# A routed expert layer on one core: the first group of slots passes the expert stage alone, and the casts of the next weights go behind it

### What is the reference?

```python
inputs_tokens = x_flat[used_tokens] * mask_flat[:, None]
inputs_tokens = inputs_tokens.reshape(capacity, e, h)
inputs_weights = jnp.take_along_axis(topk_flat, sorted_idx, axis=0)
hmid = jnp.einsum('ceh,ehi->cei', inputs_tokens, experts_inter)
hmid = jax.nn.relu(hmid)
out = jnp.einsum('cei,eih->ceh', hmid, experts_out)
out = out * inputs_weights[:, :, None]
combined = jnp.zeros((T, h), dtype=x.dtype).at[used_tokens].add(out.reshape(-1, h))
```

### What does the change do?

The loops over groups are written out as functions, and the first steps are put in another order. Before, TensorE did: turn 0, turn 1, up 0, centre the weights of expert 1, turn 2, up 1, down 0, turn 3, up 2, turn back 0, down 1. After, it does: turn 0, up 0, turn 1, up 1, down 0, turn back 0, centre, turn 2, turn 3, up 2, down 1, and from there as before. ScalarE and VectorE follow in that order. On TensorE:

```diff
-            for i in range(-1, ALL_GROUPS + 2):
-                t, m, y = i + 1, i - 1, i - 2
...
+            turn_rows(0)
+            up(0)
+            turn_rows(1)
+            up(1)
+            down(0)
+            turn_back(0)
+            centre_wi(1)
+            for i in range(2, ALL_GROUPS + 2):
+                if i == 2:
+                    turn_rows(2)
+                if i + 1 < ALL_GROUPS:
+                    turn_rows(i + 1)
+                if i < ALL_GROUPS:
+                    up(i)
+                    if i % GROUPS == 0 and i // GROUPS + 1 < EXPERTS:
+                        centre_wi(i // GROUPS + 1)
+                if i > 2:
+                    turn_back(i - 2)
+                if i - 1 < ALL_GROUPS:
+                    down(i - 1)
```

On ScalarE:

```diff
-            for i in range(-1, ALL_GROUPS + 2):
-                t, y = i + 1, i - 2
...
+            high_rows(0)
+            hidden(0)
+            high_rows(1)
+            hidden(1)
+            out_rows(0)
+            gated(0)
+            high_part(1, 0)
+            high_rows(2)
+            high_part(1, 1)
+            for i in range(2, ALL_GROUPS + 2):
+                if i > 2:
+                    out_rows(i - 2)
+                if i + 1 < ALL_GROUPS:
+                    high_rows(i + 1)
+                if i < ALL_GROUPS:
+                    hidden(i)
+                if i > 2:
+                    gated(i - 2)
+                if i < ALL_GROUPS and i % GROUPS < 2 and i // GROUPS + 1 < EXPERTS:
+                    high_part(i // GROUPS + 1, i % GROUPS)
```

On VectorE:

```diff
-            for i in range(-1, ALL_GROUPS):
-                t = i + 1
...
+            low_rows(0)
+            low_hidden(0)
+            low_rows(1)
+            gates_of(0)
+            low_hidden(1)
+            low_part(1, 0)
+            low_part(1, 1)
+            low_rows(2)
+            for i in range(2, ALL_GROUPS):
+                if i + 1 < ALL_GROUPS:
+                    low_rows(i + 1)
+                    if (i + 1) % GROUPS == 1:
+                        gates_of((i + 1) // GROUPS)
+                low_hidden(i)
+                if i % GROUPS < 2 and i // GROUPS + 1 < EXPERTS:
+                    low_part(i // GROUPS + 1, i % GROUPS)
```

More of the change, by code:

```diff
@@ new lines, in out_rows, with high_rows, hidden @@
+            def out_rows(y):
+                after(act, down_done, y)
+                after(act, y_turned, y - 2)
+                act.copy(yt[:, y % 2, :], ps3[:, 512 * (y % 2):512 * (y % 2) + PG]).then_inc(yt_made, 1)
+            def high_rows(t):
+                after(act, group_turned, t)
+                after(act, up_done, t - 2)
+                act.copy(xgt_hi[:, t % 2, :], turned(t)).then_inc(xgt_high, 1)
+            def hidden(i):
+                after(act, up_done, i)
+                after(act, down_done, i - 2)
+                act.activation(hid_hi[:, i % 2, :], [ps0, ps1][i % 2][:, :], ACT.Relu).then_inc(hid_high, 1)
@@ new lines, in gated @@
+            def gated(y):
+                e = y // GROUPS
+                if y % GROUPS == 0:
+                    after(act, gates_made, e)
+                    if e >= 2:
+                        act.wait_ge(rows_added[e % 2], 16 * SLOT_TILES * (e // 2))
+                after(act, y_turned, y)
+                for q in range(PAIR):
+                    j = y % GROUPS * PAIR + q
+                    ins = act.activation(y_sb[:, e % 2, j, :],
+                                         ps3[:, 512 * (y % 2) + PG + P * q:512 * (y % 2) + PG + P * (q + 1)],
+                                         ACT.Copy, scale=gate[:, e % 2, j:j + 1])
+                ins.then_inc(y_made, 1)
@@ new lines, in low_rows, with gates_of @@
+            def low_rows(t):
+                after(dve, xgt_high, t)
+                dve.tensor_tensor(xgt_lo[:, t % 2, :], turned(t), xgt_hi[:, t % 2, :].bitcast(F32),
+                                  ALU.subtract).then_inc(xgt_low, 1)
+            def gates_of(e):
+                par = e % 2
+                dve.wait_ge(xg_loaded[par], 16 * (e // 2 + 1))
+                if e >= 2:
+                    after(dve, y_made, (e - 2) * GROUPS + GROUPS - 1)
+                dve.tensor_copy(gate[:, par, :], xg[:, par, :, ROW_GATE + e])
+                if e == 0:
+                    order.wait("filled")
+                dve.copy_predicated(token[:, e, :], filled[:, e, :],
+                                    xg[:, par, :, ROW_TOKEN].bitcast(I32)).then_inc(gates_made, 1)
@@ new lines, in low_hidden @@
+            def low_hidden(i):
+                after(dve, hid_high, i)
+                after(dve, down_done, i - 2)
+                dve.scalar_tensor_tensor(hid_lo[:, i % 2, :], [ps0, ps1][i % 2][:, :], 0.0,
+                                         hid_hi[:, i % 2, :].bitcast(F32), ALU.max,
+                                         ALU.subtract).then_inc(hid_low, 1)
+            low_rows(0)
[3 more added lines that the diff above has]
+            low_hidden(1)
@@ new lines, in turn_rows @@
+            def turn_rows(t):
+                e, g = t // GROUPS, t % GROUPS
+                if g < 2:
+                    pe.wait_ge((xg_begun, xg_loaded)[g][e % 2], 16 * (e // 2 + 1))
+                if g == 3 and e + 1 < EXPERTS:
+                    after(pe, weights_low, 2 * (e + 1))
+                else:
+                    after(pe, xgt_low, t - 1 if g == 2 else t - 2)
+                for q in range(PAIR):
+                    ins = pe.transpose(turned(t)[:, P * q:P * (q + 1)],
+                                       xg[:, e % 2, g * PAIR + q, 0:D], ident[:, :])
+                ins.then_inc(group_turned, 1)
@@ new lines, in up @@
+            def up(i):
+                e, par = i // GROUPS, i // GROUPS % 2
+                if i % GROUPS == 0:
+                    after(pe, weights_low, 2 * e + 1)
+                after(pe, xgt_low, i)
+                after(pe, hid_low, i - 2)
+                for k in range(IT):
+                    bank = [ps0, ps1][i % 2][:, PG * k:PG * (k + 1)]
+                    w_hi, w_lo = (w[:, par, P * k:P * (k + 1)] for w in (wi_hi, wi_lo))
+                    pe.matmul(bank, w_hi, xgt_hi[:, i % 2, :], start=True, stop=False)
+                    pe.matmul(bank, w_hi, xgt_lo[:, i % 2, :], start=False, stop=False)
+                    ins = pe.matmul(bank, w_lo, xgt_hi[:, i % 2, :], start=False, stop=True)
+                ins.then_inc(up_done, 1)
@@ new lines, in turn_back, with down @@
+            def turn_back(y):
+                after(pe, yt_made, y)
+                after(pe, y_made, y - 2)
+                for q in range(PAIR):
+                    ins = pe.transpose(ps3[:, 512 * (y % 2) + PG + P * q:512 * (y % 2) + PG + P * (q + 1)],
+                                       yt[:, y % 2, P * q:P * (q + 1)], ident[:, :])
+                ins.then_inc(y_turned, 1)
+            def down(m):
+                par = m // GROUPS % 2
+                after(pe, hid_low, m)
+                after(pe, y_made, m - 2)
+                bank = ps3[:, 512 * (m % 2):512 * (m % 2) + PG]
+                for k in range(IT):
+                    h_hi, h_lo = (h[:, m % 2, PG * k:PG * (k + 1)] for h in (hid_hi, hid_lo))
+                    w_hi, w_lo = (w[:, par, D * k:D * (k + 1)] for w in (wo_hi, wo_lo))
+                    pe.matmul(bank, w_hi, h_hi, start=(k == 0), stop=False)
+                    pe.matmul(bank, w_hi, h_lo, start=False, stop=False)
+                    ins = pe.matmul(bank, w_lo, h_hi, start=False, stop=(k == IT - 1))
+                ins.then_inc(down_done, 1)
```

### Where does the old version spend its time?

How to read it: one execution, slowest core, us unless ns; L and a number is a source line. 1 busy time by engine, 2 the same in 40 slices (tenths; PEclk the granted TensorE clock), 3 DMA queues, 4 the chain that set the end, 5 groups by cost and what they waited for, 6 DMA issues and landing times. The chain is left out here.

```text
span 388.8 us, 6734 instructions
## 1 busy us (share of the span) xinstructions
PE 282.0 (73%) x2204; PEld 239.8 (62%) x2204; DVE 227.4 (58%) x881; ACT 204.2 (53%) x427; POOL 224.5 (58%) x198
## 2 busy tenths in 40 slices
PE   0577878787977878776349999999999969880000
PEld 0445656565656656454239999999998969870000
DVE  1448899979797979785816555555654534420000
ACT  1445668565657576643216677666776646451000
POOL 7000000677777777777601865868586868768681
PEclk9969999989898989896559999999999998987555
DMA  7202632444444442221053764837385433424331
GB/s 177 74 0 83 176 103 82 121 134 145 138 141 142 136 144 82 85 61 48 6 137 91 144 100 80 165 36 164 26 168 84 55 35 32 37 24 39 27 34 13
DMA packets 50707, 34.68 MB, mean 89 GB/s; under 512 B 4701, under 2 KB 46298, under 8 KB 50672
## 3 DMA queue, kind: packets, MB, share of 16 engines
q1 hardware_dynamic: 36080, 23.08, 21.2%
q0 software_dynamic: 14592, 11.16, 19.4%
HBM read 18.82 MB, written 16.58 MB: 91 GB/s over the span
## 5 line engine op out<-in xcount | busy, mean ns | idle before, releaser
L369 POOL DMA_INDIRECT out_dram<-y_sb,token x80 | 123.4, 1543 | 63.8 <-issue 37.0
L329 POOL DMA_INDIRECT slots_dram<-rows,place_no x96 | 93.9, 978 | 91.8 <-DVE place_no L700 63.6
L772 DVE SCALAR_TENSOR_TENSOR hid_lo<-ps,hid_hi 128x1024 fp32r<-128x1024 f32 x40 | 49.0, 1225 | 57.6 <-ACT hid_hi L455 57.6
L840 PE MATMUL ps<-wkv_sb,ct_sb 128*128 128x256 f32 x128 | 48.0, 478 | 22.4 <-DVEq L722 11.3
L455 ACT ACTIVATE hid_hi<-ps 128x1024 fp32r<-128x1024 f32 x40 | 41.1, 1028 | 35.9 <-PE ps L903 35.9
L922 PE MATMUL ps<-hid_hi,wo_hi 128*128 128x256 f32 x160 | 49.3, 308 | 0.0
L901 PE MATMUL ps<-xgt_hi,wi_hi 128*128 128x256 f32 x160 | 48.7, 305 | 0.0
L923 PE MATMUL ps<-hid_lo,wo_hi 128*128 128x256 f32 x160 | 46.2, 288 | 0.0
L840 PEld LDWEIGHTS ps<-wkv_sb,ct_sb 128*128 128x128 f32 x128 | 24.6, 240 | 34.7 <-issue 31.5
L924 PE MATMUL ps<-hid_hi,wo_lo 128*128 128x256 f32 x160 | 45.9, 287 | 0.0
L902 PE MATMUL ps<-xgt_lo,wi_hi 128*128 128x256 f32 x160 | 45.6, 285 | 0.0
(11 more groups left out here) (120 smaller groups left out, 589.4 us busy)
## 6 DMA issues: line engine op xcount, KB each, us to landing
xg<-slots_dram SPq DMA_DIRECT2D x8, 576.0 KB, 4.6
ct_sb<-ctx_t_dram SPq DMA_DIRECT2D x16, 256.0 KB, 3.7
x_sb<-x_dram SPq DMA_DIRECT2D x16, 256.0 KB, 4.1
out_dram<-rows SPq DMA_DIRECT2D x16, 256.0 KB, 2.4
wi_sb<-w_in_dram SPq DMA_DIRECT2D x8, 256.0 KB, 4.9
wo_sb<-w_out_dram SPq DMA_DIRECT2D x8, 256.0 KB, 5.2
slots_dram<-rows,place_no POOLq DMA_INDIRECT x96, 2.2
out_dram<-y_sb,token POOLq DMA_INDIRECT x80, 3.3
```

What stands on the lines that cost most here:

```text
L329: pool.indirect_dma_start(slots[:, :], bass.IndirectOffsetOnAxis(ap=place_no[:, duo % PLACES_RING, j:j + 1], axis=0), rows[:, c % ROWS_RIN ...
L369: pool.indirect_dma_start(out[:, :], bass.IndirectOffsetOnAxis(ap=token[:, e, j:j + 1], axis=0), y_sb[:, e % 2, j, :], None, compute_op=AL ...
L772: dve.scalar_tensor_tensor(hid_lo[:, i % 2, :], [ps0, ps1][i % 2][:, :], 0.0, hid_hi[:, i % 2, :].bitcast(F32), ALU.max, ALU.subtract).the ...
L840: pe.matmul(bank, ct_sb[:, n % RING, P * g:P * (g + 1)], wkv_sb[:, :], start=True, stop=False)
```

### How long did it take before?

| what | value |
|---|---|
| time, median of 3 runs (lowest to highest) | 392.14 us (390.57 to 394.95) |
| profiled execution, its own time | 390.49 us |
| its span | 388.8 us |
| busy PE / VectorE / ScalarE / GpSimd | 73% / 58% / 53% / 58% |
| first turn of a group (`L889`) starts | 198.54 us |
| slots of groups 1 to 4 loaded, second turn starts | 200.48 us |
| up matmuls of group 0 (`L901` to `L903`), each | 0.41 us, first at 200.82 us |
| the same of group 1, each | 0.28 us, first at 205.04 us |
| up stage of group 2 | 208.10 to 209.50 us |
| cast `xgt_hi` / `xgt_lo` | 0.38 / 0.42 us |
| Relu `hid_hi` / `hid_lo` | 1.03 / 1.23 us |
| cast `wi_hi` / `wi_lo` | 0.59 / 0.68 us |
| adds of GpSimd, 80 | 1.54 us each, then 0.30 us to the next |
| last add starts | 379.23 us |

### What was predicted before the run?

The prediction took GpSimd's chain of 80 adds at 1.85 us each to bound the expert half. A loss of 4.9 us less 1.5 us coming back gave +3.4 us, so 395.5 us, range 391.5 to 399.0.

### Did it help?

The edit cost 0.6% of the run time.

The changed kernel took 395.63 us (median of 37 runs, 393.06 to 398.39), the kernel before 393.25 us beside it (37 runs, 390.06 to 395.89). The ratio is 1.006, with a 95% interval of 1.004 to 1.008: 2.4 us slower. In the profiled executions the span went from 388.8 to 392.2 us. Busy time hardly moved: PE 283.1 us (282.0 before), VectorE 227.2 (227.4), ScalarE 204.6 (204.2), GpSimd 224.8 (224.5). What changed is when things happen.

A forecast was written before the change was run, and what follows sets the result against it.

The forecast's parts named there:

- the 1% that was given the largest chance: Whole kernel's time: chance 0.50 for within 1%, 0.43 for slower by over 1%, 0.07 for faster by over 1%.
- What bounds the expert half: Expert half: GpSimd bounds it, issuing 80 adds at 1.85 us each from 212.21 us; TensorE is done long before.
- Group 0 gains nothing: Group 0's gated copy, ending at 211.36 us before: near 210.0, or near 212.3 if low clock loses 2.3 us.
- Group 1 loses: Between the first two gated copies: about 9 us in series instead of 3.3, third add 3.8 to 6.0 us later.
- What comes back: Last add of expert 0, meeting SyncE's loads at 228.90 us: may escape in part, 0 to 4 us, taken as 1.5.
- The sum: Whole kernel: 4.9 us lost minus 1.5 us back, +3.4 us, giving 395.5 us.

### Why was the prediction right?

395.5 us was forecast, with 391.5 to 399.0; 395.63 was measured beside 393.25 for the kernel before. The kernel is slower, by 0.6%, within the 1% that was given the largest chance. The mechanism held, but two of its terms were off, in opposite directions.

- **What bounds the expert half.** The prediction took it to be GpSimd's chain of 80 adds at 1.85 us, so that a late third add moves the end. It is shown by the loads held back in both kernels: with the loads of expert 3 kept until the adds of expert 0 had landed, the changed kernel's third add came 4.4 us later than the old order's, counted from the first turn, and its last add 5.5 us later; the further 1.1 us came in the waits between experts, mostly ahead of expert 2. The two times were 5.3 us apart (roughly 3 to 7, from their intervals).
- **Group 0 gains nothing.** Its gated copy was to end at 210.0 us, or near 212.3 with TensorE at low clock for one and a half stages. It ended at 212.74, where 211.36 was before, as both stages, all 24 matmuls, ran at 0.41 us. The price was right by luck: the prediction put 2.3 us on one and a half stages (18 matmuls), but matmuls that start every 0.213 us at the low clock and every 0.118 us at the full one make that 1.7 us, and 2.3 us for the 24 that it was in this execution. Ten matmuls put into the pause of 2.28 us ahead of them brought them to 0.28 us, and so they ran when a centring and a turn stood in it, so pause and clock hang together as forecast. But the clock varied from one execution to the next: in two others with the same pause the first five to seven matmuls of group 1's up stage had the full clock, and the first add came 14.4 us after the first turn instead of 15.3. With the ten matmuls it came at 12.9. The Trainium skill says on its page "TensorE: Matmul & The Clock Gate" (section "What's actually happening") that a clock gate sets TensorE's clock by how busy it has been recently, and knows 1.2 and 2.4 GHz. By that rule the trace agrees: the granted clock was 0.50 in the window from 205 to 210 us of the changed kernel and 1.00 in that of the kernel before.
- **Group 1 loses, the main cause.** About 9 us between the gated copies of groups 0 and 1 were forecast, in place of 3.3; the trace has 9.0, and the third add started at 222.01 us instead of 215.98, at the late end of the 3.8 to 6.0 us that the prediction allowed (it put 4.9 into its sum). The 9 us are right as a sum and not in each part. Before the first up matmul of group 2 the trace has 2.7 us where the centring and the casts were to take 3.3. The three matmul stages take 4.75 us, with a turn among them, where 4.2 was forecast: 1.4 us is the span of the starts of a stage's matmuls (208.10 to 209.50 us for group 2 before the change), and its last matmul ends 0.28 us later, at 209.78. With group 0's head start alone, the third group and the casts in their old places, the third add was 1.0 us late, which is no more than two executions of the old order differ by, and the kernel as fast as before (ratio 0.9996, to 0.4%). With the third group still begun late but the casts run beside it, the copies were 7.3 us apart and the kernel again as fast as before (1.0004). So of the 5.7 us added, the place of the casts is 1.7, and what is left, 4.0, is the emptied pipeline.
- **What comes back was mis-sized.** The prediction gave it 0 to 4 us and took 1.5. In the profiled pair the last add of expert 0 landed in 4.1 us where it had needed 7.5, and GpSimd's idle time ahead of expert 1 fell from 6.66 to 3.28 us, 3.4 us. From third to last add, 2.6 us came back in all (from 163.3 to 160.6). The direction was right: the loads moved by 7.1 us (228.90 to 236.04), more than the 4.3 to 6.6 forecast, the add by 6.0, and 1.1 us of a head start was enough for most of the delay to go. That the loads did hold the add is shown in the old order: with them kept back by a wait the add landed in 4.2 us and the kernel took 0.6% less. The Trainium skill says on "DMA: Bandwidth & Descriptors" (section "SWDGE vs HWDGE vs iDMA") that transfers issued by GpSimd and by SyncE feed different internal queues of the same DMA engines, which go round between them; the 7.5 and 4.1 us agree with a shared engine, though no run here looks inside one.
- **The sum.** Forecast were 4.9 - 1.5 = 3.4 us. The profiled pair has 6.0 - 2.6 = 3.4, and the medians of 37 runs differ by 2.4. That the sum agrees with the pair to 0.1 us is luck: a too small loss met a too small return, and the third add alone moves by about 1 us between executions of one order. 395.5 us is nearer to the measured 395.63 than the step is, because the prediction started from 392.14 us for the kernel before and 393.25 was measured beside the change.

The main cause of the measured outcome: the new order holds the gated copy of group 1 back to 9.0 us behind that of group 0, GpSimd, which bounds the stage, is idle 4.96 us for it and starts its third add 6.0 us late. The time shows only 2.4 us of that because the last add of expert 0 no longer lands among SyncE's loads; with the loads of expert 3 held until the adds of expert 0 had landed, in both orders, the kernels are 5.3 us apart. Neither half of the change costs by itself as much as could be seen: with the head start alone the third add was 1.0 us late, with everything but the head start 4.3 us late, of which the better landing gave 3.6 back ahead of expert 1, and both took the time of the kernel before (0.9996, to 0.4% or 1.5 us). Together they made it 6.3 us late counted from the first turn, more than the landing could return.

### What carries over to other kernels?

To send the first item through a pipeline alone brings its own result forward only where the others did not share its waits, and it leaves the consumer to run dry behind it: look at when the second item comes, not the first. Where a slow engine bounds a stage, a late item costs in full unless some wait further on takes it up; look for a transfer that happens to meet a burst of others, since any shift of the schedule, even a harmful one, moves that meeting and hides or doubles the effect. To price such a change, put the meeting out of the way in both kernels first, and look whether the next one has moved into its place, as it did here ahead of expert 2. Take a second execution of each order before reading a difference of a microsecond from one trace.

### What was not expected of the hardware?

- A clock won in one place was lost in the next. With ten matmuls put into the pause ahead of group 1's up stage, TensorE ran up 1 and down 0 at 0.28 us a matmul and then up 2 at 0.41, after a hold-up of two short turns, a centring and idle stretches. The changed kernel did the reverse: low for up 1 and down 0, full for up 2. With the head start left out the clock was full in down 0 and low in most of up 2, as in the filled kernel, and the copies were 10.6 us apart. The same instructions do not always get the same clock: in another execution of the changed order the first seven matmuls of up 1 had the full one, and the third add came 0.9 us earlier.
- An add issued in the same moment as a 144 KB load, with 576, 256 and 256 KB behind it, landed in 7.5 us in the kernel before and in 6.8 with the head start only. Issued 1.1 us ahead of it, it landed in 4.1 us in the changed kernel, in 3.9 in that without the head start, in 3.9 in that with the casts beside the third group and in 5.4 in that with the pause filled; with the load held back, in 4.2 (old order) and 3.2 (new order). The median of all adds is 3.3 us. About a microsecond of lead goes with 1.4 to 3.6 us less, and what makes 3.2 or 4.2 us of an add that no load meets is not shown.
